# One exponential for two attention heads, a weight load in two parts, and a scale-and-shift on another engine

### What is the reference?

```python
# x: (8, 2048, 1024), one sequence per core
x = layernorm(x + causal_attention(x))        # 16 heads of 64
h = x
for l in range(2):                            # the feed-forward part, 2 layers
    q, k, v = split(shift_token(h) @ wqkv[l]) # 8 heads of 64, l2norm, rotary
    h = h + local_attention(q, k, v) @ wo[l]  # window 512
    t = layernorm(shift_token(h)) * lg + lb
    a, g = split(t @ w1[l] + b1[l])
    h = h + (a * gelu(g)) @ w2[l] + b2[l]
out = layernorm(x + h)
```

### What does the change do?

The two exponentials of a pair become one over 2,048 columns, into one of two tiles that hold both heads; the zero fills and the products use that tile's keys. The weight load of each layer becomes 8 loads of the first 1,024 columns (queries and keys) and then 8 loads of the last 512 (values), on the same semaphore. The gain and bias of the feed-forward normalisation are applied by VectorE in place of ScalarE.

```diff
--- before.py
+++ after.py
@@ -507,9 +507,9 @@
                 in_=wo_d[dc * 128:(dc + 1) * 128, :])
         B.emit("G", ld, dma="g_wa", writes=(f"wo.{dc}", "wslot"), tag=f"ld_wo{dc}")
 
-    PTW = [ar[:, o_xbfc + i * 1024: o_xbfc + (i + 1) * 1024] for i in range(4)]
-    PTK = [("xbfc.0", "xbfc.1"), ("xbfc.2", "xbfc.3"),
-           ("xbfc.4", "xbfc.5"), ("xbfc.6", "xbfc.7")]
+    PTW2 = [ar[:, o_xbfc + j * 2048: o_xbfc + (j + 1) * 2048] for j in range(2)]
+    PTK2 = [("xbfc.0", "xbfc.1", "xbfc.2", "xbfc.3"),
+            ("xbfc.4", "xbfc.5", "xbfc.6", "xbfc.7")]
     PARDEN = ctx["SCR01"]
     RDENB = ctx["RDENB"]
     ROW_AB, ROW_BB = ctx["ROW_AB"], ctx["ROW_BB"]
@@ -577,36 +577,35 @@
                     if r > 0:
                         zss[0].append((u, r))
                         zss[1].append((u, r))
+            pt2 = PTW2[p % 2]
+            ptk2 = PTK2[p % 2]
+
+            def ex(eng, pt2=pt2):
+                return eng.activation(out=pt2[:, 0:2048],
+                                      in_=bank(0, 0, 2048), func=AF.Exp)
+            B.emit("S", ex, reads=("ps0", "ps1", "ps2", "ps3"), writes=ptk2,
+                   tag=f"exp.{tc}.{hp}.{p}")
             for side in range(2):
-                h, sb, nb = HP[side]
-                bkeys = (f"ps{sb}", f"ps{sb + 1}")
-                pt = PTW[side * 2 + (p % 2)]
-                ptk = PTK[side * 2 + (p % 2)]
-
-                def ex(eng, sb=sb, pt=pt):
-                    return eng.activation(out=pt[:, 0:1024],
-                                          in_=bank(sb, 0, 1024), func=AF.Exp)
-                B.emit("S", ex, reads=bkeys, writes=ptk,
-                       tag=f"exp.{tc}.{hp}.{side}.{p}")
                 for (u, r) in zss[side]:
-                    B.emit("V", lambda eng, pt=pt, u=u, r=r: eng.memset(
-                        pt[:, u * 512:u * 512 + r * 128], 0.0),
-                        writes=ptk, tag=f"ptz.{tc}.{hp}.{side}.{p}.{u}")
+                    B.emit("V", lambda eng, pt2=pt2, side=side, u=u, r=r: eng.memset(
+                        pt2[:, side * 1024 + u * 512:side * 1024 + u * 512 + r * 128],
+                        0.0),
+                        writes=ptk2, tag=f"ptz.{tc}.{hp}.{side}.{p}.{u}")
 
         def pvst(p, side):
             h, sb, nb = HP[side]
-            pt = PTW[side * 2 + (p % 2)]
-            ptk = PTK[side * 2 + (p % 2)]
+            pt2 = PTW2[p % 2]
+            ptk2 = PTK2[p % 2]
             for u in range(2):
                 tj = 2 * p + u
 
-                def pv(eng, tj=tj, h=h, pt=pt, u=u, nb=nb, first=(tj == 0),
-                       last=(tj == ntj - 1)):
-                    return eng.matmul(out=bank(nb, 0, 512, 0, 65),
-                                      lhsT=v_t(tj, h),
-                                      rhs=pt[:, u * 512:(u + 1) * 512],
-                                      start=first, stop=last)
-                B.emit("T", pv, reads=(f"v.{tj}",) + ptk,
+                def pv(eng, tj=tj, h=h, pt2=pt2, side=side, u=u, nb=nb,
+                       first=(tj == 0), last=(tj == ntj - 1)):
+                    return eng.matmul(
+                        out=bank(nb, 0, 512, 0, 65), lhsT=v_t(tj, h),
+                        rhs=pt2[:, side * 1024 + u * 512:side * 1024 + (u + 1) * 512],
+                        start=first, stop=last)
+                B.emit("T", pv, reads=(f"v.{tj}",) + ptk2,
                        writes=(f"ps{nb}",), tag=f"pv.{tc}.{h}.{tj}")
 
         stage2(0)
@@ -819,9 +818,14 @@
 
     for dc in range(DC):
         def ld(eng, dc=dc):
-            return eng.dma_start(out=wqkv_t(dc, 0, 1536),
-                                 in_=fqkv_d[l, dc * 128:(dc + 1) * 128, :])
-        B.emit("G", ld, dma="g_fqkv", writes=(f"fqkv.{dc}", "r_wqkv", "r_w1b0", "r_w1b1", "r_w1b2", "r_wqspare"), tag=f"{L}ldqkv{dc}")
+            return eng.dma_start(out=wqkv_t(dc, 0, 1024),
+                                 in_=fqkv_d[l, dc * 128:(dc + 1) * 128, 0:1024])
+        B.emit("G", ld, dma="g_fqkv", writes=(f"fqkv.{dc}", "r_wqkv", "r_w1b0", "r_w1b1", "r_w1b2", "r_wqspare"), tag=f"{L}ldqk{dc}")
+    for dc in range(DC):
+        def ld(eng, dc=dc):
+            return eng.dma_start(out=wqkv_t(dc, 1024, 512),
+                                 in_=fqkv_d[l, dc * 128:(dc + 1) * 128, 1024:1536])
+        B.emit("G", ld, dma="g_fqkv", writes=(f"fqkvv.{dc}", "r_wqkv", "r_w1b0", "r_w1b1", "r_w1b2", "r_wqspare"), tag=f"{L}ldvv{dc}")
 
     for hh in range(2):
         hc0 = hh * 1024
@@ -957,7 +961,7 @@
                     return eng.matmul(
                         out=bank(5), lhsT=hT_t(dc)[:, ttl * 128:(ttl + 1) * 128],
                         rhs=wqkv_t(dc, 1024, 512), start=(dc == 0), stop=(dc == DC - 1))
-                B.emit("T", mm, reads=(f"fqkv.{dc}", f"hT.{dc}", "r_wqkv", "r_wqspare",
+                B.emit("T", mm, reads=(f"fqkvv.{dc}", f"hT.{dc}", "r_wqkv", "r_wqspare",
                                         "r_w1b0", "r_w1b1", "r_hT"),
                        writes=("ps5",), tag=f"{L}v.{tt}.{dc}")
 
@@ -1356,10 +1360,11 @@
                        reads=("tf0", "ps7"), writes=("tf1",), tag=f"{L}3x2.{hh}.{ch}.{dc}")
 
                 def a3(eng, dc=dc, ch=ch):
-                    return eng.activation(
-                        out=h2n_t(dc)[:, ch * 512:(ch + 1) * 512], in_=TF1[:, 0:512],
-                        func=AF.Identity, scale=LNG(l, dc), bias=LNB(l, dc))
-                B.emit("S", a3, reads=("tf1",) + FBR, writes=(f"h2n.{dc}", "r_hT"),
+                    return eng.tensor_scalar(
+                        out=h2n_t(dc)[:, ch * 512:(ch + 1) * 512], in0=TF1[:, 0:512],
+                        scalar1=LNG(l, dc), scalar2=LNB(l, dc), op0=ALU.mult,
+                        op1=ALU.add)
+                B.emit("V", a3, reads=("tf1",) + FBR, writes=(f"h2n.{dc}", "r_hT"),
                        tag=f"{L}3x3.{hh}.{ch}.{dc}")
 
         if hh == 1:
```

### Where does the old version spend its time?

How to read it: one execution, slowest core, us unless ns; L and a number is a source line. 1 busy time by engine, 2 the same in 40 slices (tenths; PEclk the granted TensorE clock), 3 DMA queues, 4 the chain that set the end, 5 groups by cost and what they waited for, 6 DMA issues and landing times.

```text
span 4630.1 us, 43319 instructions; the slowest of 8 cores (4580.4 to 4630.1 us)
## 1 busy us (share of the span) xinstructions
PE 3146.6 (68%) x11488; PEld 1076.9 (23%) x11488; DVE 1485.2 (32%) x2955; ACT 1069.7 (23%) x1273; POOL 400.2 (9%) x433
## 2 busy tenths in 40 slices
PE   3656576666436677777589687566777766884996
PEld 1212121121112222222134233122222212331432
DVE  1322322212324444444311311344444442124113
ACT  0022425345211122222210310211222222102101
POOL 0000000000012200000021020222000001210210
PEclk9867777788767755556699699776555567985886
DMA  4100000000130010001263171002000013622632
GB/s 115 22 15 0 0 0 1 0 1 0 33 86 19 10 14 1 1 1 21 28 68 31 17 67 35 13 19 23 1 1 1 1 25 41 66 49 39 62 39 57
DMA packets 210560, 118.14 MB, mean 26 GB/s; under 512 B 186108, under 2 KB 186364, under 8 KB 208272
## 3 DMA queue, kind: packets, MB, share of 16 engines
q0 software_dynamic: 200816, 81.52, 15.8%
q1 hardware_dynamic: 9504, 33.85, 2.2%
HBM read 171.25 MB, written 16.78 MB: 41 GB/s over the span
## 4 chain that ended last, share of the span: by engine, by line
PE 53%; ACT 15%; DVE 14%; issue 9%; DMA 9%; DVEq 1%; ACTq 0%; POOLq 0%; POOL 0%; SPq 0%
PE PS L1416 7%; PE PS L1376 6%; PE PS L1385 6%; ACT AR L1102 4%; PE PS L862 4%; DMA AR<-fw 3%; ACT AR L587 3%; PE PS L1004 3%; PE PS L559 3%; PE PS L605 3%; DMA AR<-fqkv 2%; PE PS L653 2%; PE PS L1093 2%; PE PS L916 2%; DVE AR L1112 1%
## 5 line engine op out<-in xcount | busy, mean ns | idle before, releaser
L1376 PE MATMUL PS<-AR 128*128 128x512 bf16 (+1 forms) x1408 | 569.5, 404 | 144.6 <-DVE AR L1399 73.9
L1385 PE MATMUL PS<-AR 128*128 128x512 bf16 (+1 forms) x1408 | 568.3, 404 | 0.0
L1102 ACT ACTIVATE AR<-PS 128x1024 bf16<-128x1024 f32 x224 | 229.4, 1024 | 742.8 <-PE PS L1093 534.1
L587 ACT ACTIVATE AR<-PS 128x1024 bf16<-128x1024 f32 x320 | 310.1, 1021 | 317.5 <-PE PS L559 199.2
L1416 PE MATMUL PS<-AR 128*128 128x512 bf16 (+1 forms) x1408 | 345.3, 403 | 3.7 <-ACT AR L1392 3.7
L1399 DVE SCALAR_TENSOR_TENSOR AR<-PS,FBIA,AR 128x512 bf16<-128x512 f32 (+1 forms) x176 | 132.1, 750 | 638.8 <-ACT AR L1392 266.7
L1135 PE MATMUL PS<-AR 128*65 128x512 bf16 x448 | 234.2, 626 | 100.3 <-DVE AR L1118 78.1
L559 PE MATMUL PS<-AR 64*128 64x512 bf16 x640 | 199.2, 487 | 138.0 <-ACT AR L587 91.9
L1392 ACT ACTIVATE AR<-PS,FBIA 128x512 bf16<-128x512 f32 (+1 forms) x176 | 121.0, 687 | 612.5 <-PE PS L1385 406.5
L862 PE MATMUL PS<-AR 128*128 128x512 bf16 x512 | 164.6, 495 | 143.5 <-DMA AR<-fqkv 119.2
L605 PE MATMUL PS<-AR 128*65 128x512 bf16 x640 | 208.1, 449 | 46.4 <-DVE AR L592 46.2
(11 more groups left out here) (162 smaller groups left out, 3430.3 us busy)
## 6 DMA issues: line engine op xcount, KB each, us to landing
AR<-fw POOLq DMA_DIRECT2D x210, 256.0 KB, 4.5
XT<-xt SPq DMA_DIRECT2D x8, 1024.0 KB, 22.6
xin_spill<-XT SPq DMA_DIRECT2D x8, 1024.0 KB, 17.2
AR<-rot SPq DMA_DIRECT2D x16, 512.0 KB, 4.0
XT<-xin_spill POOLq DMA_DIRECT2D x32, 256.0 KB, 3.9
out_xt<-XT SPq DMA_DIRECT2D x32, 256.0 KB, 2.7
AR<-fqkv POOLq DMA_DIRECT2D x16, 384.0 KB, 4.7
AR<-wkvT POOLq DMA_DIRECT2D x8, 512.0 KB, 5.6
```

Of the source, the lines that this page charges most:

```text
L587: return eng.activation(out=pt[:, 0:1024], in_=bank(sb, 0, 1024), func=AF.Exp)
L1102: return eng.activation(out=pt[:, 0:1024], in_=bank(2, 0, 1024), func=AF.Exp)
L1376: return eng.matmul(out=bank(ch, 0, 512, 0, hcs), lhsT=w[:, 0:hcs], rhs=h2n_t(dc)[:, ch * 512:(ch + 1) * 512], start=(dc == 0), stop=(dc = ...
L1385: return eng.matmul(out=bank(2 + ch, 0, 512, 0, hcs), lhsT=w[:, 0:hcs], rhs=h2n_t(dc)[:, ch * 512:(ch + 1) * 512], start=(dc == 0), stop=( ...
```

### How long did it take before?

| what | us |
|---|---|
| median of 2 runs (4597.2 and 4625.81) | 4611.51 |
| the profiled execution's own time | 4631.68 |
| its span, slowest core (core 7) | 4630.1 |
| TensorE busy, matmuls (68%) | 3146.6 |
| ScalarE busy (23%) | 1069.7 |
| VectorE busy (32%) | 1485.2 |
| exponential of 128x1024 from PSUM, L587, mean of 320 | 1.021 |
| GELU of 128x512 from PSUM, L1392, mean of 176 | 0.687 |
| TensorE idle before L559 (scores) until L587 (exponential) | 91.9 |
| TensorE idle before L605 (products) until L592 (zero fill) | 46.2 |
| TensorE idle before L862 (projection) until the weight load | 119.2 |
| TensorE idle before L1376 (first feed-forward matmul) until L1359 (gain and bias) | 57.6 |

### Did it help?

New time over old: 1.0294, so slower.

The change made the kernel slower: 1.0294 times the time of before, 95% interval 1.0245 to 1.0343. On the 4611.51 us of before that is 136 us more, 4747 us.

What follows compares the result with a forecast made beforehand. The prediction took each part to act where TensorE waits rather than where it is busy. Attention 13 + 40, weights 40 and normalisation 21 summed to 114 us more, so 4725 us, range 4680 to 4780.

Steps and rivals of the forecast that it cites:

- End of a head pair: Attention, last pair: fills wait for the whole exponential and each other, last two products start 1.25 us later, 40 us.
- Middle and start of a head pair: Attention: 0.25 us saved per pair cancels lost score overlap in the middle; about 0.4 us lost at the start, 13 us.
- The weight load: Each layer's projections wait on one semaphore for all sixteen loads, one after another: +20 us per layer, 40 in all.
- Gain and bias on VectorE: Normalisation: VectorE adds 0.44 us and 0.1 between instructions, 64 times, less waiting for ScalarE and the ends: +21 us.
- The strongest way to the other side: Attention: shorter exponential pays in full over 160 pairs (-40 us), fills hide; +21 us in all, 4633 us.

### Why was the prediction right, and which terms were mis-sized?

The prediction was a slowdown of 114 us to 4725 us; it measured 136 us, 4747 us, inside the range. The main cause is the end of each head pair in the attention: with the two exponentials joined, the zero fills of the last pair of key tiles start only after all 2,048 columns, run one behind the other on a shared key, and hold back all four products. In the traces (mean of eight cores) the 32 ends, from the last exponential to the logarithm of the denominators, took 185 us with the attention part alone and 125 before. With the attention part alone the kernel took 78 us more than before; with only the last pair of each of the 32 head pairs put back to two exponentials and separate keys, it took 4 us more, +-10, and the ends took 126 us.

- **End of a head pair, forecast 40 us: right mechanism, term too small.** The forecast delayed the last two products by 1.25 us and left their speed alone. In most head pairs the last exponential now starts 6.11 us before the logarithm, against 3.82, 2.29 us more. About 1.0 us of it is the fills (the products start 4.13 us after the exponential, where the last two started after 3.13). About 0.46 is that four products follow instead of two (1.05 us for four at the higher clock, 0.59 for two). The last 0.84 was missed: TensorE waits 3.36 us, its granted clock goes from 1.00 to 0.50, and the four products take 1.89 us instead of 1.05. On core 7 of the whole change 21 of the 32 ends are so; 8 keep the higher clock, five of them behind the same wait, and take 5.25 us. At 5.25 us throughout, the later fills and the two more products would cost 32 x (5.25 - 3.82) = 46 us, near the forecast; the other 14 or so of the 60 us are then the lower clock, by this estimate.
- **How the end splits.** With all exponentials joined but each head on its own keys, the kernel took 45 us more than before instead of 78: 33 us go with the shared key, which makes TensorE's wait longer, 3.36 us in place of 2.31. Its clock fell with either: on own keys 9 to 16 of a core's 32 ends kept the higher level, on the shared key 8 to 11. Most of the other 45 us stay at the same place, because no fill can start under a joined exponential: the ends took 157 us there, against 125 before.
- **Middle and start of a head pair, forecast 13 us, all at the start: the saving was too large.** The forecast drew a line through 0.687 us for 512 columns of another function and 1.021 for 1,024, to 1.7 us, and let a saving of 0.25 us a pair cancel a loss of the same size. The 2,048 columns took 1.877 us and the two exponentials that they replace 1.94, so 0.06 us is saved. The loss was about as assumed: ScalarE's gap ahead of the next exponential grew from 0.65 to 0.88 us, since all four score tiles now come after the whole exponential, and a pair in the middle went from 2.58 to 2.76 us. Not every pair pays that: in the traces the middles cost 14 us and the starts 9. Where a loss and a saving were to cancel, the loss was left.
- **The weight load, forecast 40 us: right.** Split alone it cost 44 us, +-12, and TensorE's wait for it went from 119.2 to 158.9 us. With the value loads on a semaphore and keys of their own, so that the projections wait for the first eight loads only, it was 10 us less than before, +-5. The forecast named the semaphore alone; by the kernel's code the region's keys, which the value loads also write, would have kept the wait as well. A landing took 4.7 us for 384 KB before and 4.4 for 256 and 2.8 for 128 after, so a third of the bytes still took 60% of the time. The Trainium skill, page "DMA: Bandwidth & Descriptors", section "Anatomy of one DMA — SWDGE (gpsimd) path", gives such a DMA a fixed part of about 2.0 us beside its bytes; the three landings agree in kind, though they leave no exact intercept.
- **Gain and bias on VectorE, forecast 21 us: right within its interval.** Alone it cost 16 us, +-5. The step took 0.546 us, not the 0.44 of a cast of that shape, but VectorE's next instruction began 0.46 us after the step did, and its wait for ScalarE was gone: a round of the normalisation was 2.04 us after and 1.77 before.
- **The strongest way to the other side**, the shorter exponential paid in full and the fills hidden, failed on both halves: 0.06 us was saved a pair, not 0.25, and TensorE's wait for the fills went from 46.2 to 101.0 us.

### What carries over to other kernels?

Before joining two instructions whose results go different ways, look at the last one of each loop: what ran under the second half (here fills and the first products) now starts after the whole, and that wait can also cost the clock of what follows. A load that is split helps only a consumer that can wait for a part of it; on one semaphore and one region key, more loads in a row are more waits in a row (+44 us here, -10 us once they were separate).

### What did the runs show of the hardware that was not expected?

- Behind waits of one length TensorE's clock fell in some head pairs and not in others. With the change, on core 7, most groups of four products behind 3.36 us of waiting took 1.89 us at a granted clock of 0.50, and five took 1.02 us, at the higher level. With each head on its own keys, of the 21 or 22 ends on a core with 2.31 us of waiting 7 kept the higher level throughout, on core 7 14. Before the change, on core 7, all 23 ends with 1.40 us of waiting kept it. What decides it within one length of wait is not shown.
- Two exponentials of 1,024 columns in a row already overlap: 1.021 us each, 1.94 for both. One of 2,048 took 1.877. The Trainium skill, page "ScalarE: Activation LUTs", section "What ACT_TABLE_LOAD costs", states 186 ns and 0.833 ns a column without pointer operands, and an overlap of about 93 ns back to back; an estimate by that page is 1.89 us for 2,048 columns and 1.99 for two of 1,024, and the trace agrees within 3%.
- A zero fill that waits for another on the same engine starts 0.19 to 0.21 us after it ends; four of them in a row took 1.92 us, of which 1.30 were work.
